# Low halves of the shared expert's hidden units: VectorE in place of GpSimd from the seventh step on

### What is the reference?

```python
x = x + tanh(g_xattn) * attention(layernorm(x), ctx)      # 8 x 256 tokens of 256
x = x + tanh(g_ffn) * ffn(layernorm(x))

def ffn(x):                                # 2048 tokens, 8 experts, 512 units
    logits = x @ router_w.T
    # top-1: each token goes to one expert, scaled by sigmoid(logit)
    xr = x[None] * scores.T[:, :, None]
    gate, up = split(einsum('eth,ehf->etf', xr, gate_up_proj))
    routed_sum = einsum('etf,efh->eth', up * silu(gate), down_proj).sum(0)
    shared = silu(x @ shared_gate_w) * (x @ shared_up_w) @ shared_down_w
    return shared + routed_sum
```

### Which lines change?

The shared steps with an index of 6 or more (6 to 11 and 35 to 38) get their low half from VectorE, placed in its program behind the taking of a finished group and ahead of the work for the blocks. It counts on a semaphore of its own, `h_split_late`, and all who wait for a low half choose between the two semaphores by the step. GpSimd keeps the low halves of steps 0 to 5 and all 32 indirect transfers. The arithmetic is the same.

```diff
+        h_split_late = sem("e_h_split_late")
...
+        SCATTER_STEP = 6
...
-            if STEPS[s][0] == "shared":
+            if STEPS[s][0] == "shared" and s < SCATTER_STEP:
                 engine.wait_ge(h_split, shared_before[s] + 1)
+            elif STEPS[s][0] == "shared":
+                engine.wait_ge(h_split_late, shared_before[s] + 1 - SCATTER_STEP)
             else:
                 engine.wait_ge(b_split, STEPS[s][1] + 1)
...
+                def shared_lo(s):
+                    dve.wait_ge(h_hi_done, s + 1)
+                    nc.vector.tensor_tensor(h_lo[:, s % 2, :], h_f[:, s % 2, :], h_hi[:, s % 2, :], ALU.subtract)\
+                        .then_inc(h_split_late, 1)
...
                         take_group(STEPS[s - 1][1], s - 1)
+                    if STEPS[s][0] == "shared" and s >= SCATTER_STEP:
+                        shared_lo(s)
                     if STEPS[s][0] == "block":
...
                 for s in range(NS):
-                    if STEPS[s][0] == "shared":
+                    if s < SCATTER_STEP:
                         hidden_lo(s)
-                    if s == 6:
+                    if s == SCATTER_STEP:
                         pool.wait_ge(slot_done, 1)
```

### Where does the old version spend its time?

How to read it: one execution, slowest core, us unless ns; L and a number is a source line. 1 busy time by engine, 2 the same in 40 slices (tenths; PEclk the granted TensorE clock), 3 DMA queues, 4 the chain that set the end, 5 groups by cost and what they waited for, 6 DMA issues and landing times. The chain is left out here.

```text
span 3731.2 us, 82053 instructions
## 1 busy us (share of the span) xinstructions
PE 2969.6 (80%) x27075; PEld 2192.3 (59%) x27075; DVE 2747.9 (74%) x7358; ACT 2343.0 (63%) x6360; POOL 1321.9 (35%) x1445
## 2 busy tenths in 40 slices
PE   0578878788878878788878878788878879888677
PEld 0356656566656656566656656566656656666454
DVE  6687786878777786877777776877777787777523
ACT  0467766677657766676757766676757766777222
POOL 2133343334323343334423343334423343334222
PEclk9899989999989999999899989999999989999799
DMA  5000001000000001000000001000000000000512
GB/s 193 29 16 17 9 25 35 17 14 21 19 29 16 12 25 35 10 15 25 19 24 17 16 25 35 9 17 22 23 24 17 17 25 22 17 17 14 183 57 77
DMA packets 81361, 115.59 MB, mean 31 GB/s; under 512 B 7328, under 2 KB 67616, under 8 KB 80160
## 3 DMA queue, kind: packets, MB, share of 16 engines
q1 hardware_dynamic: 79392, 105.86, 8.9%
q0 software_dynamic: 1536, 4.20, 0.3%
HBM read 83.54 MB, written 26.49 MB: 29 GB/s over the span
## 5 line engine op out<-in xcount | busy, mean ns | idle before, releaser
L1117 POOL TENSOR_TENSOR p_lo<-p_f,p_hi 128x512 f16<-128x512 f32 x448 | 527.0, 1176 | 1646.5 <-ACT p_hi L752 1646.5
L641 PE MATMUL o_ps<-v_hi,p_hi 128*128 128x129 f16 (+1 forms) x3840 | 752.8, 230 | 11.5 <-DVE yo L990 10.4
L643 PE MATMUL o_ps<-v_hi,p_lo 128*128 128x129 f16 (+1 forms) x3840 | 750.8, 230 | 0.0
L642 PE MATMUL o_ps<-v_lo,p_hi 128*128 128x128 f16 (+1 forms) x3840 | 749.9, 229 | 0.0
L751 ACT ACTIVATE p_f<-score 128x512 f32<-128x512 f32 (+1 forms) x960 | 575.1, 599 | 199.4 <-PE score L622 181.2
L752 ACT ACTIVATE p_hi<-score 128x512 f16<-128x512 f32 (+1 forms) x960 | 579.6, 604 | 0.0
L908 DVE TENSOR_REDUCE mx<-work 128x1 f32<-128x802 f32 x512 | 488.6, 986 | 48.9 <-PE work L571 47.1
L977 DVE TENSOR_TENSOR p_lo<-p_f,p_hi 128x512 f16<-128x512 f32 (+1 forms) x512 | 370.3, 723 | 130.2 <-ACT p_hi L752 122.5
L551 PE MATMUL work<-wkv_hi,ctx_hi 128*128 128x256 f16 (+1 forms) x1664 | 456.5, 274 | 11.0 <-DVE v_lo L880 6.8
L551 PE MATMUL work<-wkv_lo,ctx_hi 128*128 128x256 f16 (+1 forms) x1664 | 454.7, 273 | 0.0
L551 PE MATMUL work<-wkv_hi,ctx_lo 128*128 128x256 f16 (+1 forms) x1664 | 454.6, 273 | 0.0
(11 more groups left out here) (259 smaller groups left out, 6813.3 us busy)
## 6 DMA issues: line engine op xcount, KB each, us to landing
smooth<-inv_smooth SPq DMA_DIRECT2D x64, 256.0 KB, 3.4
piece<-in_w_experts SPq DMA_DIRECT2D x64, 216.0 KB, 3.1
ctx_in<-in_ctxT SPq DMA_DIRECT2D x16, 800.5 KB, 4.7
w_split<-piece_hi SPq DMA_DIRECT2D x64, 108.0 KB, 2.7
w_split<-piece_lo SPq DMA_DIRECT2D x64, 108.0 KB, 3.0
w_stage<-in_w_self SPq DMA_DIRECT2D x8, 768.0 KB, 6.8
ew_hi<-w_split SPq DMA_DIRECT2D x1, 6048.0 KB, 24.8
ew_lo<-w_split SPq DMA_DIRECT2D x1, 6048.0 KB, 41.3
```

The costliest lines, as they stand in the source:

```text
L641: nc.tensor.matmul(o, ph, v_hi[0:r, ap, k, :], start=first and j in (0, 3), stop=False, skip_group_check=True)
L642: nc.tensor.matmul(o[:, 0:D], ph, v_lo[0:r, ap, k, :], start=False, stop=False, skip_group_check=True)
L643: last = nc.tensor.matmul(o, pl, v_hi[0:r, ap, k, :], start=False, stop=final, skip_group_check=True)
L1117: nc.gpsimd.tensor_tensor(p_lo[0:r, m % RING, :], p_f[0:r, m % RING, :], p_hi[0:r, m % RING, :], ALU.subtract).then_inc(plo_pool, 1)
```

### How long did it take before?

| what | before |
|---|---|
| time, median of 3 runs | 3734.28 us (3729.08 to 3734.39) |
| the profiled execution's own time | 3732.99 us |
| its span | 3731.2 us |
| busy TensorE, VectorE, ScalarE, GpSimd | 80%, 74%, 63%, 35% |
| 3547.0 to 3569.6 us: TensorE busy, granted clock | 5.77 of 22.60 us, 0.69 |
| 3600.0 to 3690.0 us: TensorE busy, granted clock | 90.00 of 90.00 us, 1.00 |
| 3700.0 to 3718.0 us: TensorE busy, granted clock | 2.68 of 18.00 us, 0.67 |
| low half of 128x512 on GpSimd, median of 16 | 1160 ns |
| low half of 128x512 on VectorE (blocks), median of 23 | 684 ns |
| one indirect scatter on GpSimd, median of 16 | 963 ns, one each 1.27 us |
| transfers on `x_slots`, issue to landing, median | 2.4 us |

### What was expected?

The prediction took the kernel to be bound by work order at the expert layer's scatters and gathers. Gains of 9.5 + 4.5 = 14.0 us, taken from 3734.3 us, gave 3720.3 us, range 3715 to 3726.

### Did it help?

New time over old: 0.9969, so close to no change.

| | before | after |
|---|---|---|
| time, median of 7 runs each | 3733.01 us (3729.08 to 3734.39) | 3721.70 us (3716.68 to 3724.61) |
| profiled execution's own time, span | 3732.99, 3731.2 us | 3724.61, 3722.5 us |

The ratio is 0.9969, with a 95% interval of 0.9959 to 0.9980, so 7.5 to 15.3 us were saved. The forecast was 3720.3 us, a gain of 14.0 us; the medians show 11.3 us. The forecast subtracted its gain from 3734.3 us, the median of three runs of the kernel before, and the median of seven is 3733.0 us: so the time came out 1.4 us off, and the gain 2.7 us off.

The account below looks back on a forecast made before the run.

Parts of the forecast that it names:

- the place in GpSimd's queue: Expert layer: low halves wait behind 16 scatters at the seventh step and 16 gathers at the end; removing both waits saves 14.0 us.
- The scatter part: Scatters to first expert block's product: moving low halves to VectorE gains 8.7 to 11.3 us, middle 9.5 us.
- The earlier start of the scatters: At the seventh step, GpSimd starts the scatters at about 3544.8 instead of 3548.18, forecast at 3.4 us.
- The step that the block loads become the limit: After the scatters: hidden products, about 15.6 us, fit underneath; load issues at 3566.5, lands 2.4 us later, product near 3570.5.
- The slower clock: First expert block's products: TensorE idles some 7 us before them; if its clock falls, about 2.6 us is given back.
- the step that failed: At scatters and gathers: transfers keep their old length; scatters end at 3565.0, gathers stop at 3718.46 as before.
- The tail: After the gathers: three additions hide under them, the last takes 1.46 us, taking starts near 3722.2; 4.5 us saved.
- its way to the other side: At the 32 indirect transfers: VectorE's shared-memory work stretches each from 1.26 to 1.75 us, giving 3736 us.
- the side that was given 93 in 100: Whole kernel: faster by over 0.2%, chance 0.93; within 0.2% had 0.06, slower 0.01.

### Why was the prediction right, and where its sum was off?

The forecast was 3720.3 us, a gain of 14.0 us; measured were 3721.7 us and 11.3 us (ratio 0.9969, 0.9959 to 0.9980). The time fits better than the gain, 1.4 us off against 2.7 us, because the forecast counted down from 3734.3 us, the median of three runs before the change, and seven runs have 3733.0 us. From the end of VectorE's cast of the addresses, the same point in both kernels, to the end of the span the two traces differ by 11.9 us.

**Main cause: the place in GpSimd's queue.** The forecast said that the low halves stood behind 16 indirect transfers on GpSimd, at the scatters and at the gathers, and that the gain comes from taking them out of that queue. This holds. With all ten low halves on VectorE, but made to wait for the transfers, the kernel took 3735.65 us (ratio 1.0009, 1.0000 to 1.0019), and its stretch from the cast to the end was 188.6 us, against 174.7 with the change and 186.6 before. This run held the low halves back somewhat longer than GpSimd's queue did, 3.2 us at the two places together; with that taken off, an estimated 1.2 us at most is left for VectorE's faster subtraction (0.69 us against 1.16).

**The scatter part: forecast 9.5 us, measured 8.3.** With only the six low halves around the scatters moved to VectorE, the kernel took 3726.18 us (ratio 0.9978, 0.9969 to 0.9988).
- The earlier start of the scatters was forecast at 3.4 us and measured 3.25 us. In the kernel before, the chain that ended last has a low half of GpSimd (1.16 us) ahead of the first scatter, and VectorE made its hidden units after the addresses.
- The step that the block loads become the limit held: the waiting products of the shared expert ended 4.1 us before the scatters did, and from the load's issue to the first block's product it was 3.82 us (11.98 before) for a forecast of about 4.0. Two errors cancel in that: the load took 1.96 us and not 2.4, the turning and splitting behind it 1.86 us and not 1.5.
- The slower clock was forecast at up to 2.6 us, but the middle of the term let only part of it in. It cost 2.36 us, nearly all of that: after a pause of 7.6 us TensorE's granted clock was 0.52 in the next 7 us, close to the lower level of 1.2 GHz, and 12 products took 5.12 us instead of 2.76. With 34 unused products in the pause the clock was 1.00 (2.4 GHz), the 12 took 2.76 us and the stretch from the cast to the end fell by another 2.6 us (3717.80 us for the kernel, an interval that overlaps that of the change). The Trainium skill, "TensorE: Matmul & The Clock Gate", section "What's actually happening", says that the clock is gated by how busy the array has been lately; these two traces agree.
- The 16 scatters were taken at their old length. They took 21.08 us instead of 20.21 (see the step that failed).

**The tail: forecast 4.5 us, measured 3.6.** With only the last four low halves moved, the trace has 4.0 us less from the cast to the end, and the kernel took 3729.09 us (ratio 0.9992, 0.9983 to 1.0002). The stretch from the last gather to the end fell by 4.86 us, because three of the four additions of the gathered results went under the gathers, as forecast, and the last shared products were long done. It is a little more than the forecast's 4.5 us because the one addition left behind the gathers took 1.23 us and not 1.46 (the mean of the four before), and started 2.09 us behind them and not 2.24. But the gathers themselves took 21.01 us instead of 19.78.

**The step that failed: the transfers keep their length beside VectorE's added work.** The forecast took the scatters and gathers at their old length. It named contention with GpSimd only as its way to the other side, at 0.49 us for each of the 32 transfers, and put nothing of it into the sum. It is there and small: 0.87 us in the scatters and 1.23 us in the gathers, 2.1 us together, which is just what the 11.9 us of the traces lack to the forecast's 14.0. That it is just this is partly luck, as two other misses cancel. The rest of the scatter part was forecast at 9.5 us and gave 9.14 (3.25 from the earlier start, 8.16 from the earlier product, less 2.27 between that product and the first gather, the clock's cost). The end gave 4.86 us for 4.5.

Only transfers whose issue starts while VectorE runs an operation with both operands from SBUF are held up, to about that operation's end: seven of 32. Ten more such operations under the scatters brought four issues from 0.97 to 1.07 and 1.50 us (16 scatters in 22.52 us); the same ten with one operand from PSUM left them at 0.97 us (20.84 us). In the gathers, most of it comes from the additions and not from the moved low halves: two gathers beside low halves took 1.19 and 1.07 us, two beside additions 1.55 and 1.12 us, where the undisturbed took 0.95. The earlier additions are what the change set free, so their collision belongs to its price.

The Trainium skill, "SBUF — State Buffer", section "Who interferes with whom", states that a VectorE instruction with two SBUF inputs contends with a GpSimd instruction that reads SBUF, and one with at most one such input, outside the two-port modes, does not; the two runs agree with it for the issue of indirect transfers, whose addresses lie in SBUF. The same section reports of a probe that `tensor_tensor` did not stall a transfer issued from GpSimd; the indirect transfers here were held up by `tensor_tensor` operations, by up to 0.60 us in the kernel after, and the measurement decides.

The time lay in the forecast range of 3715 to 3726 us and on the side that was given 93 in 100, faster by over 0.2%: the ratio is 0.31% below 1, and its interval ends at 0.20%.

### What carries over to other kernels?

An in-order engine that issues many indirect transfers (here 16 at 1.27 us each, 20 us) should have nothing in its queue that another engine waits for during that time. When a wait of that kind goes, look for the next limit (here the landing of the transfers and the first load, 7.6 us of pause) and price the clock in full if TensorE goes idle ahead of it. Where VectorE's work can be arranged, let it read one operand from PSUM under such transfers, or count what is left of each two-operand operation when an issue starts. Whether low halves that stay on GpSimd, placed between the transfers, would gain as much was not tried.

### What did the runs show of the hardware?

- An indirect transfer's issue on GpSimd takes 0.94 to 0.97 us. The first scatter of a kernel took 1.17 to 1.18 us, also in the kernel before, where VectorE was idle as it started. If an issue starts inside a VectorE operation with two SBUF operands it is longer by what is left of that operation, less about 0.12 us: 0.57 us left gave 0.45 more, 0.71 left gave 0.60, 0.36 left gave 0.24, 0.21 left gave 0.08. Of the 32 issues in the kernel after, seven were held up.
- The hold-up needs both operands in SBUF: six microseconds of VectorE work with one operand from PSUM left every issue at 0.97 us. A VectorE operation that started after the issue did not lengthen it either (issue at 3560.33, low half at 3560.54, 0.97 us).
- VectorE and GpSimd are both slower beside each other at the end of the kernel before: four additions on VectorE took 5.85 us beside GpSimd's low halves, and 4.62 us in the run where VectorE did the low halves itself behind the gathers. One of GpSimd's low halves took 1.94 us under these additions, where the median is 1.16 us. No run changed this overlap alone.
- After TensorE's pause of 7.6 us the granted clock was 0.52 in the next 7 us; with products in the pause it was 1.00.
